# First mixture of a four-layer block: expert matrices by SyncE, scaling on ScalarE, squares and the closing order rearranged

### What does this kernel compute?

```python
# layer 2: top 2 of 8 experts for each token, hidden width 256
logits = tokens @ router_w.T
topv, topi = jax.lax.top_k(logits, K)
w = jax.nn.softmax(topv, axis=-1)
...
for e in range(n_experts):
    h = jax.nn.gelu(tokens @ w1[e].T, approximate=False)
    y = h @ w2[e].T
    out = out + gate[:, e:e + 1] * y
# layer 3: norm, input product, causal convolution over 4 taps, then a scan with 16x16 matrices A
h = _rmsnorm(x, norm_w)
u = h @ Win + b_in
u = jax.lax.conv_general_dilated(u, conv_w, ...) + conv_b
def step(hc, u_t):
    hc = jnp.einsum('bdr,drs->bds', hc, A) + u_t[:, :, None] * Bv[None]
    return (hc, jnp.einsum('bds,ds->bd', hc, Cv))
```

### What was edited?

Each block's W1 and W2 are loaded from HBM by SyncE into rings of five buffers, and the resident copies and their loads at the start go. The ring of rows grows from five to seven. ScalarE, not VectorE, multiplies the results by the gate weights; VectorE keeps the copy of the rows' targets. Twelve of the fourteen squares run at ticks 1 to 37, and two behind the last block, in banks of their own. The loop ends with the last block, and the order of what follows is written out for each engine. TensorE's transposes of a chunk (`columns`) stand behind the block's products instead of ahead of them.

```diff
-        BODY, RING = 4, 5
+        BODY, RING, WEIGHTS = 4, 7, 5
...
-        w2 = w2 + [S.sb("third_w2", GROUP)[:, :]]
+        w1, w2 = ([S.sb(f"{n}_{k}", HID0)[:, :] for k in range(WEIGHTS)] for n in ("w1", "w2"))
...
-        FETCHED_BACK, SUMMED, STATED, ROOTED, SCALED, TURNED, INPUT, CONVOLVED = 17, 15, 16, 17, 18, 19, 19, 21
+        FETCHED_BACK, SUMMED, STATED, ROOTED, SCALED, TURNED, INPUT, CONVOLVED = 18, 15, 16, 17, 18, 19, 20, 21
...
-        SQUARED, RESPONDED = 13, 40
-
-        def squares_due(t):
-            k, part = divmod(t - SQUARED, PERIOD)
-            m = SQUARED_FIRST[-1] + 2 * k + part
-            return m if part < 2 and SQUARED_FIRST[-1] <= m < NSQUARES else None
+        SQUARES_DUE = {t: SQUARED_FIRST[-1] + k for k, t in enumerate((1, 4, 7, 10, 13, 16, 18, 22, 26, 30, 34, 37))}
+        SEAM_SQUARES = range(SQUARED_FIRST[-1] + len(SQUARES_DUE), NSQUARES)
...
# SyncE, fetch(n)
+                e = sp.value_load(table.weights_at[n:n + 1, 0:1], min_val=0, max_val=(EXPERTS - 1) * HID0)
+                if n >= WEIGHTS:
+                    sp.wait_ge(s["hid"], n - WEIGHTS + 3)
+                sp.dma_start(w1[n % WEIGHTS], w1_in[:, bass.ds(e, HID0)]).then_inc(fetched[n % RING], 16)
+                if n >= WEIGHTS:
+                    sp.wait_ge(s["outp"], n - WEIGHTS + 3)
+                sp.dma_start(w2[n % WEIGHTS], w2_in[:, bass.ds(e, HID0)]).then_inc(fetched[n % RING], 16)
...
# TensorE
-                pe.wait_ge(fetched[n % RING], 16 * (n // RING + 1))
+                pe.wait_ge(fetched[n % RING], 48 * (n // RING + 1))
...
+            squares.multiplied(pe, SEAM_SQUARES[0], *seam_banks(SEAM_SQUARES[0]), turns=1)
+            squares.multiplied(pe, SEAM_SQUARES[1], *seam_banks(SEAM_SQUARES[1]), turns=2)
+            for c in range(SEAM[0] - 1, CHUNKS):
+                columns(c)
+                input_product(c, 0)
+                input_product(c, 1)
+                if c == SEAM[0] - 1:
                     responses()
...
# ScalarE
-                act.activation(w1[n % 2], W1[:, bass.ds(e, HID0)], ACT.Copy).then_inc(s["w1_in"], 1)
-                act.wait_ge(s["outp"], n)
-                act.activation(w2[n % 3], W2[:, bass.ds(e, HID0)], ACT.Copy).then_inc(s["w2_in"], 1)
+            def kept_of(n):
+                q = n % BODY
+                act.wait_ge(s["outp"], n + 3)
+                act.wait_ge(s["tags"], n + 1)
+                weight = by_row(rows[n % RING])[:, :, D + 1:TAGGED]
+                for j in range(2):
+                    kept = act.activation(outs[q][:, j * P:(j + 1) * P], outp[n % 2][:, j * P:(j + 1) * P], ACT.Copy,
+                                          scale=weight[:, j])
+                kept.then_inc(s["outs"], 1)
...
+            squares_kept(SEAM_SQUARES[0], seam_banks(SEAM_SQUARES[0]))
+            columns(SEAM[0] - 1)
+            squares_kept(SEAM_SQUARES[1], seam_banks(SEAM_SQUARES[1]))
+            channels_of(SEAM[0] - 1)
+            tokens(SEAM[0], 0)
+            tokens(SEAM[0], 1)
+            responses_kept()
...
# VectorE
-                for j in range(2):
-                    kept = dve.tensor_scalar(outs[q][:, j * P:(j + 1) * P], outp[n % 2][:, j * P:(j + 1) * P],
-                                             tags[:, j, 1:2], None, ALU.mult)
-                kept.then_inc(s["outs"], 1)
...
+            mixed(SEAM[0])
+            stated(SEAM[0])
+            convolved(SEAM[0] - 1, 0, range(1))
+            scaled_means(SEAM[0])
+            convolved(SEAM[0] - 1, 0, range(1, PAD))
+            convolved(SEAM[0] - 1, 1)
+            mixed(SEAM[1])
+            stated(SEAM[1])
+            convolved(SEAM[0], 0, range(1))
+            scaled_means(SEAM[1])
+            convolved(SEAM[0], 0, range(1, PAD))
+            for c, h in ((SEAM[0], 1), (SEAM[1], 0), (SEAM[1], 1)):
+                convolved(c, h)
...
-                W1, W2 = M.sb("W1", EXPERTS * HID0), M.sb("W2", EXPERTS * HID0)
-                coming = [(ident, t["ident"]), (rank, t["rank"]), (R, t["router0"]), (W1, t["m0w1"]), (W2, t["m0w2"])]
+                coming = [(ident, t["ident"]), (rank, t["rank"]), (R, t["router0"])]
```

More of the change, by code:

```diff
@@ L103, in __init__ @@
         self.turn = [S.bank(f"turn{k}") for k in range(turns)]
-        self.filled, self.moments, self.rstd_ready, self.held = (
-            S.sem(n) for n in "filled moments rstd_ready held".split())
+        self.moments, self.rstd_ready, self.held = (S.sem(n) for n in "moments rstd_ready held".split())
         if turns:
+            self.filled = S.sem("filled")
             self.normal, self.turned = S.sem("normal"), S.sem("turned")
@@ L1685, with mixed_space_phase @@
 SQUARED_FIRST = (6, 9, 26)
-def mixed_space_phase(nc, xs, of, W1, W2, table, sorted_rows, powers, squares, scratch, results):
+def mixed_space_phase(nc, xs, of, w1_in, w2_in, table, sorted_rows, powers, squares, scratch, results):
     with ExitStack() as ctx:
@@ L1708, in mixed_space_phase @@
         rows = [lent(2 * TAGGED) for _ in range(RING)]
-        cols, w1, w2 = ([lent(GROUP) for _ in range(2)] for _ in range(3))
+        cols = [lent(GROUP) for _ in range(2)]
         outs = [lent(GROUP) for _ in range(BODY)]
-        w2 = w2 + [S.sb("third_w2", GROUP)[:, :]]
+        w1, w2 = ([S.sb(f"{n}_{k}", HID0)[:, :] for k in range(WEIGHTS)] for n in ("w1", "w2"))
         acts = [TW[:, k * HB * GROUP:(k + 1) * HB * GROUP] for k in range(2)]
@@ L1742, in mixed_space_phase @@
                                    "w_mm w_out "
-                                   "turned cols hid act outp outs w1_in w2_in sent").split()}
-        fetched, written = ([S.sem(f"{n}{k}") for k in range(turns)] for n, turns in (("fetched", RING), ("written", BODY)))
+                                   "turned cols hid act outp outs tags sent").split()}
+        fetched, written = ([S.sem(f"{n}{k}") for k in range(turns)]
+                                     for n, turns in (("fetched", RING), ("written", BODY)))
         back_in = [S.sem(f"back_in{k}") for k in range(2)]
@@ L1763, in due @@
             return c if part == 0 and 0 <= c < CHUNKS else None
-        FETCHED_BACK, SUMMED, STATED, ROOTED, SCALED, TURNED, INPUT, CONVOLVED = 17, 15, 16, 17, 18, 19, 19, 21
-        TICKS = CONVOLVED + HALVES + PERIOD * (CHUNKS - 1)
-        assert complete(0) + 2 <= SUMMED and TICKS > BLOCKS + 2 and complete(CHUNKS - 1) == BLOCKS
+        FETCHED_BACK, SUMMED, STATED, ROOTED, SCALED, TURNED, INPUT, CONVOLVED = 18, 15, 16, 17, 18, 19, 20, 21
+        assert complete(0) + 2 <= SUMMED and complete(CHUNKS - 1) == BLOCKS
+        SEAM = range((BLOCKS - SUMMED) // PERIOD, CHUNKS)
+        assert len(SEAM) == 2 and due(SUMMED + PERIOD * SEAM[0], SUMMED) == SEAM[0]
         back = [turn_buf[:, k * CHUNKS * WIDE:(k + 1) * CHUNKS * WIDE] for k in range(2)]
@@ L1779, in copies, with seam_banks @@
             return n // 2 + 1
-        SQUARED, RESPONDED = 13, 40
-        def squares_due(t):
-            k, part = divmod(t - SQUARED, PERIOD)
-            m = SQUARED_FIRST[-1] + 2 * k + part
-            return m if part < 2 and SQUARED_FIRST[-1] <= m < NSQUARES else None
-        assert squares_due(RESPONDED - 2) == NSQUARES - 1
+        SQUARES_DUE = {t: SQUARED_FIRST[-1] + k for k, t in enumerate((1, 4, 7, 10, 13, 16, 18, 22, 26, 30, 34, 37))}
+        SEAM_SQUARES = range(SQUARED_FIRST[-1] + len(SQUARES_DUE), NSQUARES)
+        def seam_banks(m):
+            return tuple(hid) if m % 2 else (squares_b, squares_c)
+        assert len(SEAM_SQUARES) == 2 and SEAM_SQUARES[0] % 2 == 0
         block = ctx.enter_context(nc.Block(no_gpsimd_drain=True))
@@ L1806, in fetch_back @@
                     sp.dma_start(wide(back[k][:, c * WIDE:(c + 1) * WIDE]), result_view[:, k, c]).then_inc(back_in[c % 2], 16)
-            for n in range(TICKS):
-                if n < BLOCKS:
-                    fetch(n)
+            for n in range(BLOCKS):
+                fetch(n)
                 if due(n, FETCHED_BACK) is not None:
                     fetch_back(due(n, FETCHED_BACK))
+            for c in SEAM:
+                fetch_back(c)
             sp.wait_ge(s["g_out"], 2)
@@ L1848, in deviations @@
                                    ).then_inc(s["scaling"], 1)
-            for t in range(TICKS):
+            for t in range(BLOCKS):
                 if due(t, ROOTED) is not None:
                     deviations(due(t, ROOTED))
-                if t < BLOCKS:
-                    sent_back(t)
-                if 2 <= t < BLOCKS + 2:
+                sent_back(t)
+                if t >= 2:
                     landed(t - 2)
-                if t == BLOCKS + 2:
-                    pool.memset(h4[:, :, :, 0:1], 0.0).then_inc(s["zeroed"], 1)
+            landed(BLOCKS - 2)
+            landed(BLOCKS - 1)
+            pool.memset(h4[:, :, :, 0:1], 0.0).then_inc(s["zeroed"], 1)
+            for c in SEAM:
+                deviations(c)
             pool.wait_ge(front.moments, at(CHUNKS, 7, 0))
```

(75 more changed lines are left out.)

### What does the profiler show before the change?

How to read it: one execution, slowest core, us unless ns; L and a number is a source line. 1 busy time by engine, 2 the same in 40 slices (tenths; PEclk the granted TensorE clock), 3 DMA queues, 4 the chain that set the end, 5 groups by cost and what they waited for, 6 DMA issues and landing times. The chain is left out here.

```text
span 936.8 us, 24831 instructions
## 1 busy us (share of the span) xinstructions
PE 851.1 (91%) x9254; PEld 720.8 (77%) x9254; DVE 527.6 (56%) x1536; ACT 460.2 (49%) x1028; POOL 454.5 (49%) x476
## 2 busy tenths in 40 slices
PE   3999999999999879798996799999958979999996
PEld 1777777778777779787784599999945769999994
DVE  5666676765766753336888774463767622222226
ACT  5545353544535325656886674433325424444455
POOL 3233344434345436377785201247040677677774
PEclk9999999999999988899999699999979979999998
DMA  7776910000000001244333000000050132333246
GB/s 241 251 274 252 378 66 12 17 6 23 9 15 16 16 19 47 81 125 128 107 106 68 4 1 3 3 3 1 1 228 1 49 90 85 80 90 89 82 118 179
DMA packets 72145, 78.75 MB, mean 84 GB/s; under 512 B 14285, under 2 KB 55892, under 8 KB 71536
## 3 DMA queue, kind: packets, MB, share of 16 engines
q1 hardware_dynamic: 61024, 59.02, 19.8%
q0 software_dynamic: 9152, 16.84, 5.5%
q10 hardware_dynamic: 1872, 1.58, 0.5%
HBM read 31.79 MB, written 47.64 MB: 85 GB/s over the span
## 5 line engine op out<-in xcount | busy, mean ns | idle before, releaser
L459 POOL TENSOR_TENSOR attn_qd<-attn_qT,attn_qpow 128x512 f32<-128x512 f32 x32 | 51.2, 1601 | 127.7 <-DVE attn_qT L793 127.7
L1367 ACT ACTIVATE routed_hT<-routed_hid,routed_B 128x256 f32<-128x256 f32 x160 | 65.7, 470 | 89.7 <-PE routed_hid L1285 89.7
L1836 POOL DMA_INDIRECT mixed<-ssm_H,ssm_target x78 | 82.2, 1053 | 35.7 <-issue 18.5
L1199 POOL DMA_INDIRECT results<-routed_outs,routed_target x80 | 78.0, 975 | 27.0 <-issue 16.8
L1184 POOL DMA_INDIRECT queue_in<-routed_XN,routed_slot x64 | 63.4, 991 | 44.4 <-DVE routed_slot L1477 22.2
L1285 PE MATMUL routed_hid<-routed_cols,routed_W 128*128 128x256 f32 x320 | 78.2, 389 | 0.0
L1297 PE MATMUL routed_outp<-routed_W,routed_hT 128*128 128x128 f32 x640 | 77.8, 275 | 0.0
L1297 PEld LDWEIGHTS routed_outp<-routed_W,routed_hT 128*128 128x128 f32 x640 | 74.7, 192 | 0.1
L449 POOL DMA_INDIRECT sorted_rows<-attn_sent_rows,attn_slot x56 | 57.3, 1023 | 18.3 <-issue 14.1
L1285 PEld LDWEIGHTS routed_hid<-routed_cols,routed_W 128*128 128x128 f32 x320 | 59.6, 196 | 6.8
L323 ACT ACTIVATE attn_kd<-attn_turn,attn_kpow 128x256 f32<-128x256 f32 x56 | 23.5, 470 | 79.2 <-PE attn_turn L608 79.2
(11 more groups left out here) (353 smaller groups left out, 2222.8 us busy)
## 6 DMA issues: line engine op xcount, KB each, us to landing
sorted_rows<-attn_vacant SPq DMA_DIRECT2D x8, 2080.0 KB, 8.7
queue_in<-attn_empty SPq DMA_DIRECT2D x8, 645.0 KB, 6.6
routed_rows<-queue_in SPq DMA_DIRECT2D x40, 129.0 KB, 2.3
ssm_H<-sorted_rows SPq DMA_DIRECT2D x39, 130.0 KB, 2.3
results<-attn_zero SPq DMA_DIRECT2D x8, 512.0 KB, 8.2
ssm_turn_buf<-mixed SPq DMA_DIRECT2D x16, 256.0 KB, 3.4
routed_W<-m1w SPq DMA_DIRECT2D x2, 2048.0 KB, 10.0
xs<-x SPq DMA_DIRECT2D x8, 256.0 KB, 4.2
```

The source lines that it names most:

```text
L459: pool.tensor_tensor(wide(of_pair(qd, p)), wide(of_pair(qT, p)), qpow[:, p * P:(p + 1) * P].unsqueeze(1).to_broadcast([P, BATCH, P]), ALU. ...
L1199: pool.indirect_dma_start(results, bass.IndirectOffsetOnAxis(target[:, n:n + 1], 0), outs[t % KEPT_BACK][:, j * P:(j + 1) * P], None, boun ...
L1367: last = act.activation(hT[t % 2][:, m * GROUP:(m + 1) * GROUP], banks[q % 4][:, (m % 2) * GROUP:(m % 2 + 1) * GROUP], ACT.Silu, bias=B1[: ...
L1836: pool.indirect_dma_start(results, bass.IndirectOffsetOnAxis(target[:, 2 * q + j:2 * q + j + 1], 0), outs[q][:, j * P:(j + 1) * P], None, ...
```

### What were the times without the change?

| | us |
|---|---|
| median of 3 runs | 944.99 (939.58 to 947.14) |
| the profiled execution's own time | 938.59 |
| its span in the profile | 936.8 |
| PE (TensorE) busy | 851.1 (91%) |
| DVE (VectorE) busy | 527.6 (56%) |
| ACT (ScalarE) busy | 460.2 (49%) |
| POOL (GpSimd) busy | 454.5 (49%) |
| granted TensorE clock, mean | 0.959 |

### Faster or slower?

Slower: a run takes 0.91% more time than it did.

The changed kernel takes 950.1 us (median of 10 runs, 947.28 to 954.73) against 942.7 us for the kernel before (10 runs, 937.56 to 947.14): a ratio of 1.0091, 95% interval 1.0065 to 1.0117. It is slower, where 940 us were forecast.

What follows compares the result with a forecast made beforehand. In the first mixture GpSimd was taken as nearly full, 108.1 of 115.6 us, leaving 7.5 us of waits. Smoother order -4, SyncE's loads +2, behind the last block -3: -5 us, giving 940 us, range 931 to 949.

Steps and rivals of the forecast that it cites:

- later blocks are fetched ahead and pay nothing: SyncE's loads in the first mixture: only blocks 0 and 1 are delayed, charged 2 us; later blocks cost nothing.
- the gain of the new order: First mixture: smoother TensorE order wins 4 us of GpSimd's waits, and 3 us behind the last block.
- the swap on ScalarE: Each block: two weight copies of 0.42 us leave ScalarE, two scalings of about the same length come in: no gain.
- The strongest way to the other side: First mixture: 39 x 256 KB of weights slow the landings; GpSimd's waits grow 0.4 us a block, 16 us: 956 us.

### Why was the prediction wrong?

940 us were forecast, 5 us less, with a range of 931 to 949. The kernel before measured 942.7 us in the longer series and the changed one 950.1: slower by 0.91% (0.65 to 1.17). That is 1.1 us above the range, and the change went the other way than forecast. It also lies within the 1% that got the largest chance, 0.59, but this was luck: a gain of 5 us was expected, and the loss came from a step that was priced at 2 us.

**The main cause: SyncE became the engine that paces the first half of the blocks.** Each block's fetch grew from one DMA and one register load to three DMAs and two register loads, and takes 2.64 us of SyncE's time. SyncE had waited 48.2 us for free buffers before the change; after it, 0.3 us. Over 14 blocks early in the mixture GpSimd's sends of the results came at 2.55 us a block before and 2.87 after; TensorE's waits for matrices, 14.5 us in all, end with the 20th of the 39 blocks. With the loads by SyncE as the only change, the kernel took 951.27 us (1.0102 of before), and the stretch from the first row fetch to the first transpose behind the convolutions grew from 149.4 to 158.6 us. With the register load of the expert's address taken out of the changed kernel, the DMAs and bytes the same, that stretch fell from 159.4 to 151.8 and the kernel took 943.48 us; with it made twice, the stretch rose to 179.6 and the kernel took 972.47.

**The step that failed: "later blocks are fetched ahead and pay nothing".** SyncE's loads were charged 2 us in the sum; alone they cost 9.2 us of the stretch, about 5 ahead of the first send and 4.2 from the first to the end of the last. The prediction priced a fetch by the issue rows alone, 0.5 us a DMA, charged the first two blocks 2 us, and took SyncE for idle enough to run ahead. An issue was even cheaper than that, 0.33 to 0.38 us. What was missed are the two register loads of a fetch, one of them new. The timeline shows them only as gaps of about 0.75 us between the issues, but the view of their source line shows them: 0.28 us for the load and 0.15 us for the register instruction behind it, 39 times. In the trace of the kernel before the expert's address stands in the same way on ScalarE, 0.29 and 0.15 us, so that the price could have been read. 39 fetches of 2.64 us are 103 us, and with the fetches of results among them SyncE went from 374.24 to 487.9 us almost without a wait. So the rings of five and seven buffers were not filled ahead. In the changed kernel as a whole the first send came 3.7 us later after the first fetch (13.8 us against 10.0).

The Trainium skill, page Perfetto Trace Analysis, section "What "DMA-bound" means", says that an issuing engine is the limit where its track is solid with DMA slices, and that large descriptors then matter. In this case the trace differs, and the measurement decides: SyncE was the limit with DMA slices on only 1.04 of 2.64 us, and taking away a register load, with the descriptors unchanged, gave 7.6 us back. Whether larger descriptors would have helped, no run shows.

**Right: the gain of the new order, as far as it stands alone.** GpSimd's work of 108.1 us from the first to the end of the last send was rightly seen as the floor, and at most its waits as the prize: 4 us in the blocks and 3 behind the last one were counted. With the squares and the closing order rearranged and nothing else, the sends took 112.4 us instead of 115.6 and what follows them 21.5 instead of 23.8, and the kernel took 933.20 us, 0.9897 of before. Laid on top of SyncE's loads, the same order took 2.2 us off the stretch instead of 5.7 in the profiled executions; by the median times it was about 8 us instead of 10, so that the loads ate up much of its gain is not shown.

**Half right: the swap on ScalarE.** Two copies of 0.42 us a block went and two scalings of 0.37 us came, so the length was judged well and "no gain" followed. The place in the stream was not looked at. A scaling on ScalarE needs VectorE's copy of the rows' targets, which stands behind the means scaled for the norm, and these wait for GpSimd's powers of the variances. The last such wait is 3.65 us, with squares and a chunk's tokens queued behind it on ScalarE. With only the scaling put back on VectorE the stretch behind the last send fell from 26.0 to 22.4 us, and the kernel took 945.91 us, 1.0016 of before instead of 1.0091.

**The strongest way to the other side had the right side and the wrong mechanism.** It let the 39 x 256 KB of added traffic slow the landings until GpSimd waited 0.4 us a block more, for 956 us. GpSimd did wait 25.3 us for scaled results instead of 13.5, but its 3.7 us of waits for landings vanished. With the same loads at fixed addresses 7.6 of the 10.0 us were gone, and the sends took 113.4 us, where they took 112.4 with the same order and no loads.

### What carries over to other kernels?

Before work moves to an engine that looks idle, add up its whole stream per iteration, with register loads and their gaps, and hold it against the time of an iteration: here 2.64 us a fetch looked short enough against the mean of 115.6 / 39 = 2.96 us a block, but early in the mixture a block took 2.55 us. So compare with the stage where the blocks are fastest. A deep ring helps as far as the engine that fills it can run ahead; here its waits for buffers went from 48.2 to 0.3 us, and where such waits vanish, it is worth asking whether that engine has become the limit. When an operation changes engines, look also at what stands ahead of its inputs and behind it in the new stream, as its length alone says nothing of that.

### What did the runs show of the hardware?

Loading a DMA's address into a register took more of SyncE's time than issuing the DMA: the gap ahead of the issue was 0.74 us with the load and 0.04 without it, and a second load in a row added 0.54 us a fetch, against 0.33 to 0.38 us for most issues. The load instruction itself is 0.28 us of that (median of 39), and the register instruction behind it 0.15. An issue with a fixed address took 0.43 us, one with a register's offset 0.33 to 0.38.

The added 10 MB of loads cost the blocks little. The mean busy share of the 16 DMA engines over the stretch was 0.39 with the order alone and 0.60 with the loads at fixed addresses, yet the sends took 112.4 and 113.4 us. The other differences of that kernel from the order alone are 2.5 us ahead of the first send and 4.5 us behind the last send, where the scaling is on ScalarE.
